# Attention queries of two segments: one round of causal mask matmuls for both diagonals

**Profiler page.** One profiled execution on the slowest core, in us unless ns is written; L12 is line 12 of the kernel. 1 busy time (PEld: TensorE's weight loads), 2 busy tenths in 40 slices (PEclk: granted clock), 3 DMA queues, 4 the chain that ended last, 5 costly groups with the idle time before them and its releaser, 6 DMA issues. The chain is left out here.

```text
span 1876.4 us, 34666 instructions
## 1 busy us (share of the span) xinstructions
PE 1732.2 (92%) x13888; PEld 1041.5 (56%) x13888; DVE 1328.3 (71%) x2168; ACT 957.8 (51%) x1220; POOL 471.8 (25%) x853
## 2 busy tenths in 40 slices
PE   6989999999999899798879999999987499999997
PEld 3544454545444455577644444444443278888886
DVE  5676898999972645677779999999829866545454
ACT  3203677777776344444227777777763243434332
POOL 4321222222222221332312222222226552000000
PEclk9975999999999989899859999999998699999999
DMA  6350332233300020123445345544234131000000
GB/s 238 123 133 4 53 55 43 41 54 55 47 12 1 0 90 1 59 109 132 130 55 71 54 57 71 71 59 54 34 99 135 36 84 34 23 0 23 1 23 23
DMA packets 57895, 112.10 MB, mean 60 GB/s; under 512 B 19687, under 2 KB 20727, under 8 KB 57224
## 3 DMA queue, kind: packets, MB, share of 16 engines
q1 hardware_dynamic: 54104, 98.81, 26.0%
q0 software_dynamic: 2048, 9.51, 1.7%
q10 hardware_dynamic: 1584, 1.57, 0.2%
HBM read 77.36 MB, written 32.51 MB: 59 GB/s over the span
## 5 line engine op out<-in xcount | busy, mean ns | idle before, releaser
L1138 ACT ACTIVATE att_probs<-banks 128x1024 f32<-128x1024 f32 x576 | 586.9, 1025 | 311.4 <-PE banks L1042 311.3
L1178 DVE TENSOR_REDUCE att_chunk_max<-banks 128x2 f32<-128x1024 f32 (+2 forms) x640 | 629.0, 1009 | 78.5 <-PE banks L1032 35.7
L1065 PE MATMUL banks<-att_probs,att_v_unit 128*17 128x256 f32 (+1 forms) x5120 | 369.7, 371 | 0.9 <-ACT att_probs L1138 0.3
L976 POOL TENSOR_SCALAR_AFFINE_SELECT att_probs<-att_probs 128x256 f32<-128x256 f32 x512 | 198.9, 406 | 678.2 <-ACT att_probs L1138 678.2
L1022 PE MATMUL banks<-att_k_stack,att_q_stack 48*128 48x512 f32 (+3 forms) x1536 | 316.2, 421 | 21.0 <-PEq L150 7.0
L1042 PE MATMUL banks<-att_q_stack,att_k_stack 50*128 50x512 f32 (+3 forms) x1536 | 296.5, 424 | 14.6 <-DMA att_q_stack<-shift_rows 7.5
L1042 PEld LDWEIGHTS banks<-att_q_stack,att_k_stack 50*128 50x128 f32 x1536 | 132.9, 189 | 253.6 <-issue 186.8
L1022 PEld LDWEIGHTS banks<-att_k_stack,att_q_stack 48*128 48x128 f32 x1536 | 159.1, 203 | 62.2 <-ACT att_probs L1138 18.3
L1065 PEld LDWEIGHTS banks<-att_probs,att_v_unit 128*17 128x17 f32 x5120 | 91.7, 96 | 99.5 <-issue 72.5
L1843 PE MATMUL banks<-ffn_x_high,ffn_w_high 128*128 128x512 f32 (+1 forms) x352 | 139.1, 395 | 3.0 <-DVE ffn_hidden L1923 1.5
L1843 PE MATMUL banks<-ffn_x_low,ffn_w_high 128*128 128x512 f32 (+1 forms) x352 | 137.7, 391 | 0.0
(11 more groups left out here) (174 smaller groups left out, 2582.3 us busy)
## 6 DMA issues: line engine op xcount, KB each, us to landing
att_q_stack<-q_parts SPq DMA_DIRECT2D x192, 128.0 KB, 5.0
q_parts<-proj_parts SPq DMA_DIRECT2D x32, 512.0 KB, 3.0
att_k_stack<-k_parts SPq DMA_DIRECT2D x96, 128.0 KB, 6.9
k_parts<-proj_parts SPq DMA_DIRECT2D x20, 512.0 KB, 2.7
att_k_stack<-k_parts SPq DMA_DIRECT2D x96, 64.0 KB, 4.5
gate_up_room<-in_qweight_gu SPq DMA_DIRECT2D x8, 688.0 KB, 5.4
x<-in_x SPq DMA_DIRECT2D x4, 1024.0 KB, 11.0
out<-x SPq DMA_DIRECT2D x16, 256.0 KB, 2.1
```

The lines of the kernel that those rows point to most:

```text
L976: pool.affine_select(out=block, in_=block, compare_op=ALU.is_ge, fill=0.0, base=0, pattern=[[0, 2], [1, P]], channel_multiplier=-1).then_i ...
L1065: mm = nc.tensor.matmul(out_bank[h][32 * j:32 * j + VW, a - h * 512:b - h * 512], v_unit[slot][:, kb, j % GV, :], probs[(base + s) % PROB_ ...
L1138: nc.scalar.activation(probs[(c * NS + s) % PROB_SETS][p][:, :, :], ring[(begin + pos) % RING][:, :, :], ACT.Exp, scale=1 / HD ** 0.5).the ...
L1178: r = nc.vector.reduce_max(tile[:, 2 * p:2 * p + 2, to:to + 1], banks[:, :, at:at + b - a], AX.X)
```

**Timings so far.**

| what | value |
|---|---|
| median of 3 runs | 1874.76 us (1871.04 to 1880.83) |
| the profiled execution | 1878.13 us, span 1876.4 us |
| PE busy in the span | 1732.2 us (92%), 13888 matmuls |
| DVE busy | 1328.3 us (71%) |
| ACT busy | 957.8 us (51%) |
| L1022 query score matmuls | 1536, 421 ns mean |
| L1029 mask matmuls, 128 columns | 1024, 242 ns mean |
| L1032 mask matmuls, 64 columns | 1024, 199 ns mean |
| L1178 and L1173 maxima on DVE | 640 at 1009 ns and 64 at 1225 ns |

**Task.**

```python
x = x + _layernorm(_L0_attn_ref(_layernorm(x), Wq, Wk, Wv, Wo))
...
scores = jnp.einsum('bkgqd,bkmd->bkgqm', qg, k) / np.sqrt(HEAD_DIM)
causal = jnp.tril(jnp.ones((s, s), dtype=bool))
scores = jnp.where(causal, scores, -jnp.inf)
attn = jax.nn.softmax(scores, axis=-1)
out = jnp.einsum('bkgqm,bkmd->bkgqd', attn, v)
```

**Patch.** Of the nine query slots three hold two segments that both end on the diagonal. Before, each segment had its score matmuls and then its own four mask matmuls. Now both segments' scores are written first, and then four mask matmuls cover both diagonals: their output goes to two column blocks of the bank, and their moving operand repeats the mask by a broadcast. Only the first segment's matmul has `start`, and `stop` moves to the last one. The columns that are computed stay the same. Slots of one segment keep their instructions. (The title under which the change came also names layer 1's projection from halves; the diff has nothing of it, the kernel before has that already.)

```diff
+def masked_columns(bank, ends, back, width):
+
+    if len(ends) == 1:
+        return bank[:, ends[0] - back:ends[0] - back + width].unsqueeze(1)
+    step = ends[1] - ends[0]
+    return bank[:, :].rearrange("p (n w) -> p n w", w=P)[:, (ends[0] - P) // P:ends[1] // P:step // P, P - back:P - back + width]
...
-                for qt, a, b, at in placed(QUERY_SLOTS[s]):
-                    diagonal = b == (qt + 1) * P
+                segs = placed(QUERY_SLOTS[s])
+                ends = [at + b - a for qt, a, b, at in segs if b == (qt + 1) * P]
+                for n, (qt, a, b, at) in enumerate(segs):
                     for e in range(2):
                         rows = slice(e * HR, e * HR + SR)
                         mm = nc.tensor.matmul(banks[:, e, at:at + b - a], q_stack[slot][rows, p, qt * P:(qt + 1) * P],
-                                              k_stack[slot][rows, p % KP, a:b], start=True, stop=not diagonal)
-                    if not diagonal:
-                        continue
-                    end = at + b - a
+                                              k_stack[slot][rows, p % KP, a:b], start=(n == 0), stop=(n + 1 == len(segs) and not ends))
+                if ends:
+                    masks = lambda e, back, width: masked_columns(banks[:, e, :], ends, back, width)
+                    by = lambda rows, width: k.mask_q[rows, 0:width].unsqueeze(1).broadcast_to([HR, len(ends), width])
                     for e in range(2):
                         rows = slice(e * HR, (e + 1) * HR)
-                        nc.tensor.matmul(banks[:, e, end - P:end], k.pick[rows, HR:HR + P], k.mask_q[rows, :], start=False, stop=False)
+                        nc.tensor.matmul(masks(e, P, P), k.pick[rows, HR:HR + P], by(rows, P), start=False, stop=False)
                     for e in range(2):
                         rows = slice(e * HR, (e + 1) * HR)
-                        mm = nc.tensor.matmul(banks[:, e, end - HR:end], k.pick[rows, 0:P], k.mask_q[rows, 0:HR], start=False, stop=True)
+                        mm = nc.tensor.matmul(masks(e, HR, HR), k.pick[rows, 0:P], by(rows, HR), start=False, stop=True)
                 mm.then_inc(q_scores_ready, 1)
```

**Effect.** The kernel now needs 1.2% less time.

| what | before | after |
|---|---|---|
| median, first comparison (4 executions each) | 1877.80 us (1871.04 to 1885.47) | 1854.41 us (1852.91 to 1859.71) |
| ratio, first comparison | | 0.9879, 95% interval 0.9834 to 0.9925 |
| median, second comparison (21 and 10 executions) | 1874.39 us | 1861.74 us (1853.71 to 1869.52) |
| ratio, second comparison | | 0.9929, 95% interval 0.9899 to 0.9959 |
| span of the profiled execution | 1876.4 us | 1851.2 us |

The change makes the kernel faster, by 1.2% in the first comparison and by 0.7% in the second, larger one. One of the 21 executions of the kernel before, at 1894.20 us, counts as slow and is left out of the ratio.

A forecast was written before the change was run, and what follows sets the result against it. TensorE was taken to bound both attention stages, with VectorE 9% behind. 172 paying entries times 0.045 us give 8 us, 0.4%, off the kernel before: 1867 us, range 1857 to 1876 us.

The forecast's parts named there:

- The bottleneck: In both attention stages TensorE sets the pace, busy 98.66 of 100 us, VectorE 90.65; small savings show in full.
- The saving of an entry: In each two-segment query entry, dropping the second segment's own masks saves 0.03 to 0.05 us, taken as 0.045 us.
- The number of entries that pay: Of 192 two-segment entries, some 20 in the two heads win nothing; 172 times 0.045 us is 8 us.
- The clock: Entries in the trace's stretch at 0.50 of the clock would gain twice as much, but they are few.
- strongest way to a slower time: Less head work keeps TensorE 30 us longer at 0.50 clock, costing 12 us: 1879 us; slower by over 0.5%, chance 0.07.
- No new wait: In the attention, VectorE gets its scores no later than before, so no new wait follows.
- usual rate of the two-block operand: In the merged mask matmuls, the broadcast operand and two-block output stream at the usual rate; otherwise over 1884 us.

**Why the prediction was wrong.**

The prediction gave 1867 us, 8 us less than before, a range of 1857 to 1876 us, and the largest chance, 0.55, to a change within 0.5%. The first comparison had 1854.41 us, below the range and 1.2% faster. With ten more executions the change stands at 1861.74 us, 0.7% faster. Two things were wrong: an entry of two segments saves 0.07 us and not 0.045, and the granted clock is no fixed part of the kernel. The first alone would have given 1863 us (1875 less 12), inside the range; the clock took the first comparison below it.

Some times below are compared "at equal low clock". TensorE runs for some 200 us of each execution at 1.2 GHz in place of 2.4, how long differs from one execution to the next, and over 107 executions of all kernels the time goes by 0.38 us for each us of it. That share is taken out of the comparison.

**What causes the gain.** Both segments' scores now stand next to each other, and that is nearly all of it. A kernel with this order alone, and every mask matmul kept, took 1863.11 us beside 1872.93 for the kernel before; at equal low clock it was 11.7 us faster. The whole change was 12.1 and 12.4 us faster in its two comparisons. One unit (a sequence and four heads) took 26.58 us before, 26.19 us with the order alone and 26.16 us with the whole change. Before, the second segment's score matmuls came behind a mask round of 64 columns. Their fp32 weights take 203 ns to load (mean); the load began with that mask round, and the round was over in about 0.03 us. Now the load begins with the first segment's scores and runs beside them.

Two things show that what stands ahead of the second scores sets their price. With only the two mask rounds of the first segment exchanged, so that 128 columns stand ahead of the second scores, the unit fell from 26.58 to 26.41 us, by 0.028 us for each entry and with the same instructions. And the whole change saved the more, the longer the first segment is: 0.05 us where it has 128 columns (0.628 to 0.577 us) and 0.11 us where it has 256 (0.618 to 0.512 us), though both kinds of entry have the same score and mask columns in sum. The 0.03 us a unit that the saved mask matmuls bring is small beside this.

**The bottleneck: right.** The prediction said that TensorE paces the attention and that VectorE's 9% of slack would let the gain through. After the change TensorE is busy for 98.66 us of 100 and VectorE for 91.66, and in 320 us the key scores waited 2.8 us for VectorE, as before. The saving of an entry shows in full: four entries at 0.05 us and two at 0.11 us make the 0.42 us that a unit gained.

**The saving of an entry: the step that failed.** The prediction worked out 0.03 to 0.05 us saved per entry of two segments and took 0.045 us. Six entries of each kernel went from 0.622 to 0.555 us, so by 0.067 us, and the unit with its six entries lost 0.42 us, 0.07 us for each. The mechanism behind it was also not the right one. The entry was priced as mask rounds saved: a whole entry of two segments (0.61 us) less one of a single segment (0.48 us) less the mask columns that stay. That price has no term for what stands ahead of the second scores, and it gives the same saving to every entry, where 0.05 and 0.11 us were measured. The mask rounds save little: keeping all 768 matmuls cost 0.03 us of the 0.42 us a unit. Most of what was saved stands in the scores: from a segment's first score matmul to its first mask matmul, summed over both segments, 0.34 us before (mean of the same six entries), and 0.285 us after from the first score matmul to the first mask matmul; the other 0.01 to 0.02 us lie in the mask rounds, which the new order shortens by itself. The prediction did not ask why the second scores took 0.21 us for 256 columns behind masks where the first ones took 0.13 us.

**The number of entries that pay: right.** The prediction left out the 20 entries of the heads, where queries run alone. With the change in the heads alone the kernel took 1874.97 us, a ratio of 1.0022 (0.9984 to 1.0060) to before. 172 entries times the measured 0.07 us give 12.0 us, and the comparison at equal low clock has 12.1 and 12.4.

**The clock: treated as fixed, and it varies.** The prediction took the low stretch of the one trace as a part of the kernel, and named a longer one as its strongest way to a slower time. That rival is not what happened. It went the other way in the first comparison: the granted clock of layer 0 rose from 0.50 to 1.00 at 160 us in the first profile of the change, and at 194 us before, and that is nearly all of a lead of 14.0 us at the end of the first unit, out of 25.2 us between the two spans. The kernel before, run again, had the rise at 187 us and times from 1868.01 to 1882.42 us; the change run again had it at about 165 us and times up to 1869.52 us. The four executions of the first comparison had 191 us of low clock, the ten later ones 207 us, and an execution pays 0.38 us for each. So 6 of the first comparison's 23 us come from a short low clock that the later executions did not have: luck, as far as is shown. Over all 14 executions of the change the low clock took 202.5 us and over 57 of the kernel before 209.6 us, a difference below twice its standard error, so whether the change shortens it a little is open. The kernel before was a little unlucky in the first comparison, with a median of 1877.80 us against 1873.40 in ten later executions and 1874.39 in 21 others.

**No new wait, usual rate of the two-block operand: right.** Two mask matmuls of 256 columns in two blocks took what four of 128 took in the kernel with the new order alone (0.13 us to the next round in both).

**What to carry to other kernels.**

Where matmuls with different weights alternate, look at what streams while the next weights are loaded. Here a load of 203 ns (fp32) stood behind a mask round of 64 columns, over in 0.03 us, and 256 score columns in its place took 0.11 us off an entry of 0.62 us, 128 score columns 0.05 us. Taking instructions away may bring much less than a new order does: here 0.03 of 0.42 us. And where a trace has a stretch at half the clock, list the clock of every execution before a difference of 1% is put down to an edit: compare at equal low clock, or read the period of a steady unit, which repeats within 0.03 us of 26.58 in layer 0.

**What was not expected of the hardware.**

- In one execution of the kernel before TensorE was busy for 10.00 of 10 us from 160 us on and the clock still stayed at 0.50 until 194 us; in one with the heads merged it stayed until about 209 us. In one of the change it rose at 160 us, though the matmuls from 155 to 160 us were those of the kernel before. The Trainium skill, page "TensorE: Matmul & The Clock Gate", section "What's actually happening", has the low clock as the default that activity releases, and says that the point of the rise varies from run to run. The traces agree that it varies, here by tens of us; that busy rows release it soon they do not bear out, with 10.00 of 10 us busy and 0.50 of the clock for over 30 us. What ends the low stretch stays open.
- A us at the low clock costs 0.38 us of time and not half a us. The rows of the kernel before agree: from 160 to 190 us, at 0.50, VectorE was busy for 16.3 us of 30, and at full clock for 90.65 us of 100. So the attention went on at about 0.6 of its full pace with TensorE at half the clock. Why at more than half is not shown.
- Four mask matmuls of 128 columns with four weight loads took 0.13 us, the same as two of 256 columns with two loads: with equal and light weights the number of matmuls was nearly free.
